# Pool taken out of most of an FFN, its work in the attention loop spread over other half steps, and the first output projection moved up

### What is the reference?

```
h   = relu(layernorm(x))
hs  = layernorm(h) * s1 + b1;  ht = layernorm(h_target) * s1 + b1
q   = (ht @ Wq + bq) / sqrt(32);  k = hs @ Wk + bk;  v = hs @ Wv + bv     # 8 heads
p   = softmax(where(adj != 0, q @ k.T, -1e30))                            # 2048 x 2048 per head
ht  = ht + (p @ v) @ Wo + bo
ht  = layernorm(ht) * s2 + b2
out = x + ht + gelu(ht @ W1) @ W2
```

### What was edited?

- Attention loop: Pool's sum of gathered parts moves from half step 6 of 8 to half step 4, and the mask conversions from half steps 5 to 12 of 16 to 6 to 11, 13 and 14. VectorE centres the first target group inside the last four steps.
- Behind the loop: `project_out(0)` goes ahead of the last unit's transposes and waits for one score half less. The last unit's three VectorE copies go to ScalarE. `turn3` transposes in two halves of 64 rows, and its copies and low parts go by these halves.
- FFN: Pool's share of the GELU's low parts (2 of 8 blocks) and the addition of x to the layer norm's output go to VectorE. Pool keeps `norm3`, and normalises the contexts of groups 2 and 3 and adds the last parts behind the layer norms of groups 1 and 2. In `middle(1)` the first `back` of group 0 goes ahead of the last layer norm operations.
- `ht2` and the spread reciprocals lie in other places, and SyncE's order is adapted.

```diff
...
 PV_LAG = 2
-GATHER_AT = 6
+GATHER_AT = 4
 SUM_LAG = 2 * HG + GATHER_AT
...
-POOL_LOW = (1, 3)
-VECTOR_LOW = tuple(f for f in range(FC) if f not in POOL_LOW)
...
-        rsps = [hid_place.bitcast(F32) for hid_place in (hidTh, hidTl, hidTh)]
+        rsps = [hid_place.bitcast(F32) for hid_place in (hidTh, hidTl)]
         w1h_c, w1l_c = (w.rearrange("p (c f) -> p c f", c=DC) for w in (w1h, w1l))
...
         cins = [cin0[:], cin1[:], cin2[:], cin_rest]
-        rsps.append(probT[:, :, :, :].rearrange("p b s t -> p (b s t)")[:, DC * GT:2 * DC * GT].rearrange(
-            "p (c n) -> p c n", c=DC))
+        rsps += [probT[:, :, :, :].rearrange("p b s t -> p (b s t)")[:, k * DC * GT:(k + 1) * DC * GT].rearrange(
+            "p (c n) -> p c n", c=DC) for k in (2, 1)]
         m1 = mask[:, 1, :, :].rearrange("p a n -> p (a n)")
...
-        ht2 = vals[:, 0:2 * GB, :]
+        ht2 = prob[:, 2, :].rearrange("p (b d) -> p b d", d=D)
...
         s_g = sem("gelu_done")
-        s_gl = sem("gelu_low_part_vector")
-        s_glp = sem("gelu_low_part_pool")
+        s_gl = sem("gelu_low_part")
         s_f2 = sem("ffn2_done")
...
+        def hidden_bank(half):
+            return bank[2 + half].rearrange("p (c j t) -> p c j t", c=DC, j=GB)
+        def hidden_half(hid_place, half):
+            return hid_place.rearrange("p c (j s t) -> p c j s t", s=2, t=HALF)[:, :, :, half, :]
...
             store_part(i, H + 4)
-            sp.wait_ge(s_cn, NORM_PIECES)
-            spread_reciprocals(2)
             store_part(i, H + 5)
...
+            sp.wait_ge(s_pv, NPAIR * H - 1)
+            spread_reciprocals(2)
             store_part(TRIPS, -2)
...
             store_reciprocals(TRIPS - 1, 1)
+            load_target(2)
             store_sum(TRIPS, -1)
...
                     sp.dma_start(xres, rows(x, g)).then_inc(s_xr, 16)
-                if g + 2 < NG:
+                if g == 1:
                     load_target(g + 2)
...
+            CONVERT_AT = (6, 7, 8, 9, 10, 11, 13, 14)
             step = [0]
...
                         add_parts((i * BCH // 2 + t - SUM_LAG) // H)
-                    if fresh and 5 <= j < 5 + PIECES // 2:
+                    if fresh and j in CONVERT_AT:
                         load = 16 * (i + 2) if p == 1 else 16 * (i + 1)
-                        for k in (2 * (j - 5), 2 * (j - 5) + 1):
+                        for k in (2 * CONVERT_AT.index(j), 2 * CONVERT_AT.index(j) + 1):
                             convert(pp, k, (s_adj0, s_adj1)[pp], load)
...
                                 split_weights(n // (2 * WPIECES), n // WPIECES % 2, n % WPIECES)
-                    if last and p == 1 and j >= NORM_FROM:
+                    if last and p == 1 and NORM_FROM <= j < NORM_FROM + 2:
                         normalise(j - NORM_FROM)
...
-            def add_x(g):
-                pool.wait_ge(s_n3, GB * (g + 1))
-                pool.wait_ge(s_xr, 16 * (g + 1))
-                for j in range(GB):
-                    pool.tensor_tensor(xres[:, j, :], xres[:, j, :], ht2[:, g % 2 * GB + j, :], ALU.add).then_inc(s_xh, 1)
-            def gelu_low(g):
-                for f in POOL_LOW:
-                    pool.wait_ge(s_g, 2 * (FC * g + f + 1))
-                    pool.tensor_tensor(gell[:, f, :], gel[:, f, :], gelh[:, f, :].bitcast(F32),
-                                       ALU.subtract).then_inc(s_glp, 1)
             norm3(0)
-            add_parts(NPAIR * DC - 1)
-            for g in range(NG):
-                gelu_low(g)
-                add_x(g)
-                if g + 1 < NG:
-                    norm3(g + 1)
+            for g in range(NG - 1):
+                norm3(g + 1)
+                pool.wait_ge(s_n2, GB * (g + 2))
                 if g == 0:
+                    normalise(NG - 2)
+                    add_parts(NPAIR * DC - 1)
+                elif g == 1:
                     normalise(NG - 1)
...
-            for w in range(PV_LAG):
-                step(TRIPS, w, False, True)
+            def copy_rest(j):
+                act.wait_ge(s_trD, (NPAIR * H - 1) * len(VECTOR_FULLS) + VECTOR_FULLS.index(j) + 1)
+                act.activation(half_of_turned(-1, j), turned_bank(-1, j), ACT.Copy).then_inc(s_evD, 1)
+            exps(TRIPS, -1)
+            copy_rest(0)
+            copy_full(TRIPS, -1, 1)
+            copy_full(TRIPS, -1, 2)
+            copy_rest(3)
+            copy_context(TRIPS, -2)
+            copy_rest(4)
+            for j in (5, 6, 7):
+                copy_full(TRIPS, -1, j)
...
             def copy3(g):
-                for c in range(DC):
-                    act.wait_ge(s_t3, DC * g + c + 1)
+                for half in range(2):
+                    act.wait_ge(s_t3, 2 * g + half + 1)
                     if g == 0:
-                        act.wait_ge(s_cn, NORM_PIECES * (NG - 1))
+                        act.wait_ge(s_cn, NORM_PIECES * (NG - 2))
                     else:
                         act.wait_ge(s_f1, FC * g)
-                        act.wait_ge(s_c3l, DC * g)
-                    act.activation(hidTh[:, c, :], bank[2 + c], ACT.Copy).then_inc(s_c3, 1)
+                        act.wait_ge(s_c3l, 2 * g)
+                    act.activation(hidden_half(hidTh, half), hidden_bank(half), ACT.Copy).then_inc(s_c3, 1)
...
             mask3(0)
+            copy_context(TRIPS, -1)
             copy3(0)
...
+            def centre(g, js=range(GB)):
+                if g == 0 and 0 in js:
+                    dve.wait_ge(s_w1, 16)
+                    dve.wait_ge(s_htin, 16)
+                elif g > 0:
+                    dve.wait_ge(s_htin, 16 * (g + 1))
+                for j in js:
+                    dve.scalar_tensor_tensor(htin[:, j, :], htin[:, j, :], mv_h[:, TARGETS[g], j, 0:1], s1_row[:],
+                                             ALU.subtract, ALU.mult).then_inc(s_cen, 1)
...
                     copy_full(i, w - 1, 3)
+                if i == TRIPS - 1 and w >= BU - GB:
+                    centre(0, (w - (BU - GB),))
                 if w % H == TURN_STEP and due(H):
...
-            def centre(g):
-                if g == 0:
-                    dve.wait_ge(s_w1, 16)
-                dve.wait_ge(s_htin, 16 * (g + 1))
-                for j in range(GB):
-                    dve.scalar_tensor_tensor(htin[:, j, :], htin[:, j, :], mv_h[:, TARGETS[g], j, 0:1], s1_row[:],
-                                             ALU.subtract, ALU.mult).then_inc(s_cen, 1)
+            def add_x(g):
+                if g >= 0:
+                    dve.wait_ge(s_n3, GB * (g + 1))
+                    dve.wait_ge(s_xr, 16 * (g + 1))
+                    for j in range(GB):
+                        dve.tensor_tensor(xres[:, j, :], xres[:, j, :], ht2[:, g % 2 * GB + j, :],
+                                          ALU.add).then_inc(s_xh, 1)
...
-                centre(g)
+                if g > 0:
+                    centre(g)
                 for j in range(GB):
...
                 if g == 0:
-                    copy_full(TRIPS, -1, 4)
                     denominators(TRIPS, -1)
...
                 gelu_low(g - 1, 7)
+                add_x(g - 1)
                 dve.wait_ge(s_mv3, GB * (g + 1))
...
                                              ALU.subtract, ALU.mult).then_inc(s_n1, 1)
+                if g == 1:
+                    back(0, 0)
                 dve.wait_ge(s_r3, g + 1)
...
-                for c in range(DC):
-                    dve.wait_ge(s_c3, DC * g + c + 1)
-                    dve.tensor_tensor(hidTl[:, c, :], bank[2 + c], hidTh[:, c, :].bitcast(F32),
+                for half in range(2):
+                    dve.wait_ge(s_c3, 2 * g + half + 1)
+                    dve.tensor_tensor(hidden_half(hidTl, half), hidden_bank(half), hidden_half(hidTh, half).bitcast(F32),
                                       ALU.subtract).then_inc(s_c3l, 1)
...
-                if g >= 0 and f not in POOL_LOW:
+                if g >= 0:
                     dve.wait_ge(s_g, 2 * (FC * g + f + 1))
...
-            copy_full(TRIPS, -1, 0)
-            copy_full(TRIPS, -1, 3)
             middle(0)
...
                         gelu_low(g, f)
-                for j in range(GB - 1):
+                    add_x(g)
+                for j in range(1 if g == 0 else 0, GB - 1):
                     back(g, j)
...
                     pe.wait_ge(s_wol, 16)
-                    pe.wait_ge(s_mx, NPAIR * PCH)
+                    pe.wait_ge(s_mx, NPAIR * PCH - 1)
                 else:
...
                 pe.wait_ge(s_evA, NPAIR * H * len(SCALAR_FULLS))
-                pe.wait_ge(s_ctx, NPAIR * H)
...
                             pe.wait_ge(s_n3, GB * g + j + 1)
-                        mm = pe.transpose(bank[2 + c][:, j * P:(j + 1) * P],
-                                          ht2[:, g % 2 * GB + j, c * P:(c + 1) * P], ident[:])
-                    mm.then_inc(s_t3, 1)
+                        for half in range(2):
```

(17 more changed lines are left out.)

### What does the profiler show before the change?

One profiled execution on the slowest core, in us unless ns is written; L12 is line 12 of the kernel. 1 busy time (PEld: TensorE's weight loads), 2 busy tenths in 40 slices (PEclk: granted clock), 3 DMA queues, 4 the chain that ended last, 5 costly groups with the idle time before them and its releaser, 6 DMA issues.

```text
span 648.3 us, 19271 instructions
## 1 busy us (share of the span) xinstructions
PE 609.1 (94%) x7561; PEld 417.6 (64%) x7561; DVE 551.2 (85%) x1027; ACT 526.2 (81%) x802; POOL 294.2 (45%) x436
## 2 busy tenths in 40 slices
PE   4999799999999999999999999999998999899998
PEld 3565466666666666666666666666665666889887
DVE  6997789998999899999998999899998998666832
ACT  3667699999999999999999999999999966342641
POOL 3586056228505721850573085247417565531521
PEclk9999999999999999999999999999999999899999
DMA  8988841440171145017113501721283233221021
GB/s 296 351 197 187 314 103 59 165 107 32 56 223 56 54 147 129 27 60 221 59 51 119 160 27 51 204 83 49 74 282 103 79 98 108 66 99 33 32 67 33
DMA packets 57796, 75.51 MB, mean 116 GB/s; under 512 B 5198, under 2 KB 49131, under 8 KB 55531
## 3 DMA queue, kind: packets, MB, share of 16 engines
q1 hardware_dynamic: 57706, 74.29, 38.0%
HBM read 51.13 MB, written 16.84 MB: 105 GB/s over the span
## 4 chain that ended last, share of the span: by engine, by line
PE 45%; DVE 24%; issue 7%; ACT 5%; POOL 4%; SPq 2%; DMA 1%; DVEq 0%; POOLq 0%; ACTq 0%
DVE prob L1174 18%; PE score L1429 10%; PE pv L1485 7%; PE trA L1485 6%; DVE probT L1154 3%; ACT prob L935 3%; PE pv L1468 3%; PE trA L1468 2%; PE score L1567 2%; PE trA L1591 1%; POOL gathered L780 1%; ACT probT L949 1%; PE trB L1591 1%; DMA cparts_scr<-cpart 1%; PE pv L1591 1%
## 5 line engine op out<-in xcount | busy, mean ns | idle before, releaser
L1174 DVE CUSTOM_DVE_ANT_0 prob<-score,mask 128x1024 f32<-128x1024 f32 x256 | 307.7, 1220 | 37.6 <-PE score L1429 34.4
L935 ACT ACTIVATE prob<-prob,minrow 128x2048 f32<-128x2048 f32 x128 | 256.5, 2004 | 7.6 <-POOL minrow L805 7.1
L1429 PE MATMUL score<-kst,qst 128*128 128x512 f32 x512 | 172.3, 437 | 10.7 <-DVE minhalf L1174 8.3
L805 POOL TENSOR_SCALAR minrow<-minhalf 128x1 f32<-128x1 f32 x128 | 37.3, 291 | 243.9 <-DVE minhalf L1174 242.7
L728 POOL TENSOR_SCALAR mask<-mask 128x256 f32<-128x256 int32 x112 | 120.9, 1080 | 9.0
L1429 PEld LDWEIGHTS score<-kst,qst 128*128 128x128 f32 x512 | 80.8, 187 | 56.2 <-DVE minhalf L1174 42.1
L1468 PEld LDWEIGHTS pv<-ident,prob 64*128 64x128 f32 x1024 | 72.9, 138 | 44.9 <-DVE probT L1154 15.8
L1468 PEld LDWEIGHTS trA<-ident,prob 64*128 64x128 f32 x1024 | 72.9, 138 | 40.5 <-DVE probT L1154 15.4
L1468 PE MATMUL pv<-ident,prob 64*128 64x64 f32 x1024 | 87.8, 226 | 8.5 <-ACT probT L949 5.1
L1468 PE MATMUL trA<-ident,prob 64*128 64x64 f32 x1024 | 87.9, 226 | 4.3 <-DVE probT L1154 1.1
L1468 PE MATMUL trB<-ident,prob 64*128 64x64 f32 x1024 | 88.9, 227 | 0.0
(11 more groups left out here) (162 smaller groups left out, 992.6 us busy)
## 6 DMA issues: line engine op xcount, KB each, us to landing
mask<-in_adj SPq DMA_DIRECT2D x8, 2048.0 KB, 9.3
cparts_scr<-cpart SPq DMA_DIRECT2D x64, 128.0 KB, 2.0
gathered<-cparts_scr SPq DMA_DIRECT2D x64, 128.0 KB, 2.8
qst<-parts_scr SPq DMA_DIRECT2D x28, 256.0 KB, 10.2
kst<-qst SPq DMA_DIRECT2D x48, 128.0 KB, 2.4
parts_scr<-mask SPq DMA_DIRECT2D x6, 512.0 KB, 5.9
ctx_scr<-gathered SPq DMA_DIRECT2D x16, 128.0 KB, 1.9
mask<-in_L_gnn_W SPq DMA_DIRECT2D x2, 1024.0 KB, 7.1
```

Of the source, the lines that this page charges most:

```text
L805: pool.tensor_scalar(minrow[:, t % (MR // 2):t % (MR // 2) + 1], minhalf[:, 2 * t % MR:2 * t % MR + 1], minhalf[:, (2 * t + 1) % MR:(2 * t ...
L935: act.activation(a, a, ACT.Exp, bias=minrow[:, t % (MR // 2):t % (MR // 2) + 1], scale=-1.0, accum_out=denrow[:, p % 2, c, h:h + 1]).then_ ...
L1174: dve.tensor_tensor_reduce(out=prob[:, PLACE[t % PR], half * CH:(half + 1) * CH], in0=score[n % 2][:], in1=mask[:, p % 2, c, half * CH:(ha ...
L1429: mm = pe.matmul(score[n % 2][:, k * GT:(k + 1) * GT], qst[:, p % 2, h, c * P:(c + 1) * P], kst[:, h, at:at + GT], start=True, stop=True)
```

### What were the times without the change?

| | |
|---|---|
| time, median of 3 | 649.24 us (648.65 to 650.43) |
| profiled execution | 650.11 us, span 648.3 us |
| busy, share of the span | TensorE (PE) 94%, VectorE (DVE) 85%, ScalarE (ACT) 81%, Pool 45% |

### What was expected?

ScalarE was taken as nearly always busy in the attention loop, TensorE as the FFN's bound. Terms -2.8, -3, -3.4, -1, +2.6, +1.6 and +0.5 (centring in the loop) gave -5.5 us: 643.5 us, range 638.5 to 648.0.

### What happened to the run time?

The kernel needs nearly the same time, 0.5% more.

The changed kernel takes 652.24 us (651.54 to 653.70, 7 runs) against 649.24 us: 1.005 times as long, with a 95% interval of 1.0033 to 1.0067. It is slower by 3.0 us, where 643.5 us were predicted, and lies outside the range. One of the seven runs of the kernel before took 3105.32 us, for a reason that is not known; the ratio leaves it out. The profiled execution took 653.24 us with a span of 651.1 us.

The account below looks back on a forecast made before the run.

Parts of the forecast that it names:

- the loop's separate half steps: Attention loop: separating Pool's sum and mask conversions ends ScalarE's 5.6 us of waits for late minima; half counted, -2.8 us.
- the strongest way to the other side: Early sums delay minima (+4 us instead of -2.8), FFN waits bring low clock (+3 more): about 653 us; slower 0.06.
- The start of the output projection: Last scores to first FFN product: projection starts about 2 us earlier, copy and centring leave VectorE's chain; -3 us.
- FFN group 0: FFN, third output block: addition put ahead ends a 1.77 us wait and the low clock after it; -3.4 us.
- transposes in halves: FFN: transposes in two halves may save 0.3 us in each of four groups; about -1 us.
- FFN groups 1 and 2: VectorE adds x before an addition with 0.4 us to spare: 1.3 us wait each, +2.6; low clock in one, +1.6.

### Why was the prediction wrong?

**The main cause.** 643.5 us were forecast and 652.24 measured. In the attention loop Pool takes, for every half step, the row minimum that ScalarE's next exp waits for. In the same order it sums parts of the context, which SyncE gathers from memory by DMA. The change moved these sums two half steps forward, from half step 6 of 8 to half step 4. In the last of the 8 pairs of target blocks the gather was issued at 485.79 us, while Pool stood ready for it at 485.5 us: Pool waited 4.62 us, ScalarE's next exp waited 4.29 us for its minimum, TensorE waited 3.65 us for ScalarE and then ran at 0.50 of its clock from 498 to 502 us. With that single sum put back to half step 6 the kernel took 648.14 us instead of 652.24, 4.1 us less than the changed kernel and more than the whole loss of 3.0 us.

**Why that gather is late.** It waits for two stores of 128 KB, whose issue ended at 480.15 us; they were issued behind over 4 MB of loads (two weight matrices, three contexts, target rows and more). They landed a median of 6.4 us after their issue, where the median store of this kind took 2.0 us, and the gather could go out only at 485.79 us. From 472 to 484 us the DMA engines were busy all the time (shares of 0.99 to 1.07). With most of these loads issued behind the gather, and the sum left where the change had put it, the gather went out at 479.83 us and the kernel took 646.30 us. The Trainium skill, "DMA: Bandwidth & Descriptors", section "Queues, rings and completion order", says that SyncE's DMAs have one ring on each of the 16 DMA engines, and that descriptors are consumed in ring order on each of them. The trace agrees: 6.4 instead of 2.0 us behind the loads. No run issued the loads from another engine, so the order in the ring and the mere load on the DMA engines are not told apart.

**The step that failed: the loop's separate half steps, -2.8 us.** The prediction took 5.6 us of ScalarE's waits for late minima, counted half as gained, and named the early sums' wait for their gathers only as the strongest way to the other side (+4 us instead of -2.8), within a 6% chance of slower. That wait came: alone, in the kernel before, the new order raised the time to 651.83 us (+2.7); undone in the changed kernel it gave 648.80 us (-3.4). Taken as +3.4 for -2.8, this term makes 6.2 of the 8.7 us between forecast and result. The gain that was hoped for is real when the gather is in time: with the loads behind the gather ScalarE waited 3.1 us for minima in the whole run, against 7.9 us with Pool's old order, and the kernel took 646.30 us against 648.80. Of these 2.5 us the profiles show 1.3 us in the exps of the last pair; the order of the loads differs too, so not all of it need be this term's. What was not done was to look up, in the trace of before, when the gathered parts landed against the half step that was now to use them: the last pair's gather was issued at 485.05 us, the half step began at 483.84 us.

**The start of the output projection, -3 us: about 2 came.** The forecast was a projection that starts 2 us earlier and a shorter part of VectorE in the chain from there to the first FFN matmul. Against the kernel before, the last exp but one started 6.13 us late and the first projection 4.00 us, so 2.1 us were made up. The chain from there to the first FFN matmul hardly shortened, 15.38 us after 15.54. VectorE no longer holds it up: before, TensorE waited 1.45 us for VectorE right ahead of that matmul, now it does not. But from 535.43 us, where it had waited 0.77 us for ScalarE's copies, TensorE now works without a wait until the FFN; the layer norm was done at 541.7 us, and its transposes started at 542.29, right behind the last context product. No run separates this term.

**FFN group 0, -3.4 us: right in the profile, 1.9 us at full clock.** The forecast was that the third output block of the first 512 tokens no longer waits 1.77 us, and no longer runs at the low clock behind that wait. The wait is gone, and from the first FFN matmul to the transposes behind that block the changed kernel took 20.06 us instead of 23.50. But 1.5 us of this was a spell of low clock in the profiled execution of before (0.57 in 561 to 565 us). In the kernel before with Pool's loop order alone changed, the same block waited 1.69 us and then took 2.98 us, at full clock:

```profile
563.37 0.39 PE L1592 MATMUL pv<-kst 128*128 128x256 f32 x1 [1.69 <-DVE mask L1298]
...
566.35 1.04 PE L1583 MATMUL score<-ident,vals 128*128 128x128 f32 x8
```

Of 25 runs of the kernel before 10 show a mean granted clock of 1.000, with a median of 648.36 us; the other 15, below it, have 649.38 us. So a spell is paid in part of the runs, by about 1 us; where it lies in those without a profile is not shown. A term read off one execution's clock was counted as if every run paid it. Two parts of the change act on the wait itself, and no run separates them: the addition goes ahead of the next group's last layer norm operations, and Pool no longer multiplies beside these (see the last section). The prediction named the first alone. With transposes in halves the next block started 0.63 us behind the start of the transposes instead of 0.79, 0.6 us if all four groups gain that, not 1.

**FFN groups 1 and 2, +2.6 us and a spell of clock: the waits were right, the spell did not come.** The forecast was a wait of 1.3 us in each, since VectorE now adds x ahead of an output addition that had 0.4 us to spare. TensorE waited 1.00 and 1.01 us (the four operations took 1.42 us, not 1.7), and each group grew by 1.2 us. The clock stayed at 1.00 through the FFN. With the first output addition put ahead in these groups too the kernel took 649.74 us, 2.5 us less.

**What the rest is worth.** With Pool's old order in the loop, everything else changed, the kernel took 648.80 us, the same as before within its interval (0.999 to 1.0011). In its profile, against that of the kernel before, the way from the last exp but one to the first FFN matmul was 1.5 us shorter, and group 0 gained 1.9 us at full clock. This was given back by 2.5 us in groups 1 and 2, by 0.5 us in the loop's last steps, where VectorE now centres (the exps' lag against the kernel before grew from 0.77 to 1.29 us there; that centring is its cause is not shown), and by 0.36 us that lie outside the span (time less span: 1.78 us in the kernel before, 2.14 after, medians). These 0.36 us stay unexplained; with the loop's order alone changed they do not appear. A spell of low clock at 76 to 80 us, behind which the exps come 1.1 us later, stays unexplained too: the profiles of the changed kernel and of two of its five variants show it, that of the kernel before does not.

### What carries over to other kernels?

Before work that consumes a DMA is moved earlier on an engine that works in order, look up in the trace the landing of that DMA at every place where it recurs, the first and the last round above all: here the loads for the next stage stood ahead of it in the queue. A consumer that is not urgent should stand behind the producer of what others wait for, or its load be issued ahead of the bulk. An addition put before a chain that had 0.4 us to spare costs what it takes less that slack, and a low clock seen in one execution need not be a cost of every run.

### What did the runs show of the hardware?

- In the changed kernel TensorE waited 3.65 us up to 496.69 us and was busy for 1.31 of the 4 us from 494 us; that stretch was granted 0.73 of the clock, the two stretches of 4 us behind it 0.50 and 0.92. All 21 runs of the three kernels in which Pool waits for that gather show a mean granted clock below 1.000; of the 32 runs of the four variants in which it does not, 17 show 1.000. Waits of 1.00 us in the FFN had no such spell; one of 1.77 us had one in its profile, one of 1.69 us had none. The Trainium skill, "TensorE: Matmul & The Clock Gate", section "What's actually happening", knows only 1.2 and 2.4 GHz, and the trace's 0.50 and 1.00 agree (the values between them are means of stretches).
- VectorE's last layer norm operations slowed down while Pool multiplied beside them. Kernel before, VectorE and Pool in group 0, then VectorE in group 1, where Pool was idle:

```profile
556.43 3.58 DVE L1289 SCALAR_TENSOR_TENSOR mask<-mask,rstd,rows 128x256 f32<-128x256 f32 x4
```
```profile
556.19 3.53 POOL L740 TENSOR_TENSOR probT<-probT 128x256 f32<-128x256 f32 x4
```
```profile
586.82 1.67 DVE L1289 SCALAR_TENSOR_TENSOR mask<-mask,rstd,rows 128x256 f32<-128x256 f32 x4
```

  Four operations took 3.58 us beside Pool and 1.67 us without it; in the changed kernel, with Pool idle, they took 1.66 us in group 0 too. In group 1 of the kernel before the third block did not wait. So these 1.9 us are part of why the first output addition came so late in group 0, and by their size they could be all of it.
